# Expert tiles of 256 rows with stationary weights in a macaron MoE block

**Profiler page.** The page is one execution under the profiler, slowest core; times in us unless marked ns, Lnnn a source line. Parts: engine busy times, 40 slices in busy tenths (PEclk is TensorE's granted clock), DMA queues, the critical chain, the costliest instruction groups (busy, mean ns, idle before and its releaser), DMA issues. The chain is left out here.

```text
span 1025.6 us, 20449 instructions
## 1 busy us (share of the span) xinstructions
PE 881.1 (86%) x5453; PEld 712.2 (69%) x5453; DVE 683.7 (67%) x2412; ACT 577.1 (56%) x1768; POOL 629.3 (61%) x689
## 2 busy tenths in 40 slices
PE   4787678359999999569999999985799999996897
PEld 3676557348888888436776777774588888885786
DVE  6786756426666666347999998876366666663765
ACT  3324321036666666379988888751366666663332
POOL 3777777736666666470688887677266666664321
PEclk9698878769999999879999999997799999998999
DMA  9411111223333333150121211112233333322653
GB/s 241 149 48 45 45 45 45 65 69 92 87 92 90 90 91 84 58 158 22 48 78 56 76 38 43 35 43 64 73 89 90 90 91 88 93 80 84 180 155 104
DMA packets 110015, 84.91 MB, mean 83 GB/s; under 512 B 15314, under 2 KB 99412, under 8 KB 109908
## 3 DMA queue, kind: packets, MB, share of 16 engines
q1 hardware_dynamic: 92288, 48.69, 18.2%
q0 software_dynamic: 16896, 34.90, 10.1%
q10 hardware_dynamic: 724, 0.01, 0.0%
HBM read 42.88 MB, written 40.66 MB: 81 GB/s over the span
## 5 line engine op out<-in xcount | busy, mean ns | idle before, releaser
L794 POOL DMA_INDIRECT results<-YO,XS x272 | 260.6, 958 | 173.7 <-DVE YO L782 170.4
L774 DVE SCALAR_TENSOR_TENSOR H<-bank,XS,SG 128x256 f32<-128x256 f32 x272 | 131.6, 484 | 125.6 <-ACT SG L817 124.2
L868 PEld LDWEIGHTS bank<-WOE,HT 128*128 128x128 f32 x1088 | 142.8, 191 | 54.8 <-issue 54.5
L868 PE MATMUL bank<-WOE,HT 128*128 x1088 | 172.2, 281 | 2.3 <-ACT HT L821 2.3
L953 POOL DMA_INDIRECT pairs<-PAY,POS x128 | 135.6, 1060 | 58.9 <-issue 28.7
L817 ACT ACTIVATE SG<-bank,XS 128x256 f32<-128x256 f32 x272 | 129.2, 475 | 75.4 <-PE bank L856 75.4
L411 POOL DMA_INDIRECT pairs<-PAY,POS x128 | 128.2, 1002 | 57.8 <-issue 30.8
L821 ACT ACTIVATE HT<-bank 128x256 f32<-128x256 f32 x272 | 104.7, 385 | 58.9 <-PE bank L874 58.7
L854 PE MATMUL bank<-WEH,XSL 128*128 x272 | 131.8, 484 | 0.4 <-DVE XSL L786 0.4
L786 DVE TENSOR_TENSOR XSL<-bank,XSH 128x128 fp32r<-128x128 f32 x272 | 79.3, 291 | 49.0 <-ACT XSH L825 28.1
L856 PE MATMUL bank<-WEH,XSH 128*128 x272 | 109.2, 402 | 0.0
(11 more groups left out here) (198 smaller groups left out, 1803.4 us busy)
## 6 DMA issues: line engine op xcount, KB each, us to landing
XS<-pairs SPq DMA_DIRECT2D x272, 65.0 KB, 1.9
Y<-results SPq DMA_DIRECT2D x32, 256.0 KB, 3.2
YF<-results SPq DMA_DIRECT2D x32, 256.0 KB, 3.4
results<-YO,XS POOLq DMA_INDIRECT x272, 2.2
pairs<-PAY,POS POOLq DMA_INDIRECT x256, 2.4
out<-X SPq DMA_DIRECT2D x16, 256.0 KB, 2.4
pairs<-pad_rows SPq DMA_DIRECT2D x16, 65.0 KB, 2.6
stage<-L_ffn_w_in_eDF SPq DMA_DIRECT2D x1, 1024.0 KB, 11.1
```

What stands on the lines that cost most here:

```text
L774: dve.scalar_tensor_tensor(out=H[:, i % 2, :], in0=bank[2 + i % 2][:, F:2 * F], scalar=gate(i), in1=SG[:, i % 2, :], op0=ALU.mult, op1=ALU ...
L794: pool.indirect_dma_start(results, bass.IndirectOffsetOnAxis(ap=XS[:, u, AT_DEST:AT_DEST + 1].bitcast(U32), axis=0), YO[:, u, :], None).th ...
L868: mm = pe.matmul(bank[6 + i % 2][:, 0:D], HT[:, i % 2, c * P:(c + 1) * P], WOE[:, ds(e * FC * D + c * D, D)], start=(c == 0), stop=(c == F ...
```

**Old kernel.**

- time, median of 3: 1025.59 us
- profiled execution: own time / span: 1027.29 us / 1025.6 us
- mean granted TensorE clock (share of full): 0.926
- busy: PE / weight loads / VectorE / ScalarE / GpSimd: 881.1 / 712.2 / 683.7 / 577.1 / 629.3 us
- from 218 to 420 us (202 us of the first expert stage): PE / weight loads / VectorE / ScalarE / GpSimd busy: 202.00 / 169.77 / 129.82 / 137.44 / 126.16 us
- granted clock in that stretch: 0.99

**Reference program.**

```python
def ffn(x):                                    # 8192 tokens of 128
    scores = x @ router                        # [a, 8]
    gates = sigmoid(scores where in the top 2, else -inf).T
    routed_in = x[None] * gates[:, :, None]    # gate on the input
    mid = einsum('ead,edf->eaf', routed_in, w_in)
    sw = einsum('ead,edf->eaf', routed_in, w_swiglu)
    out = einsum('eaf,efd->ead', silu(mid) * sw, w_out)
    shared = (silu(x @ w_in_sh.T) * (x @ w_sw_sh.T)) @ w_out_sh.T
    return shared + out.sum(0)
x = x + 0.5 * ffn(layernorm(x))
x = x + attention(layernorm(x))
x = x + 0.5 * ffn(layernorm(x))
```

**Modification.** A tile has 256 rows, loaded as two halves of 128; 71 tiles (fixed, as many as 16384 pairs and 8 experts can need) replace 136 of 128 rows. ScalarE multiplies the rows by their gates (`XG`) ahead of the transposition. The up projections are computed transposed: chunks of 128 x 128 of the expert's weights are stationary, and the 256 rows move, so that `silu(.) * (.)` comes out as `HT` with no transposition of the hidden tile. VectorE copies the high and low weights of the tile's expert (1024 columns) to a fixed buffer `WX`, so that only this copy and the down products use the register offset. ScalarE takes over the halving from VectorE. Two indirect DMAs send a tile. Table, pad rows and the split weights are laid out accordingly.

```diff
-    CAP = N + P
+    CAP = N + 2 * P
-    XB = 16
-    NT = -(-(TOPK * T + E - 1) // SLOTS) * SLOTS
+    XB = 8
+    NT = TOPK * T // 2 + E - 1
...
                 def _(dve):
+                    no = Numbers(dve, "dve")
+                    no.ahead(0)
...
                             dve.wait_ge(k["e_silu"], done + i + 1)
-                            dve.scalar_tensor_tensor(out=H[:, i % 2, :], in0=bank[2 + i % 2][:, F:2 * F], scalar=gate(i),
-                                                     in1=SG[:, i % 2, :], op0=ALU.mult, op1=ALU.mult)\
+                            dve.wait_ge(k["e_up1"], done + i + 1)
+                            dve.tensor_tensor(HT[:, i % 2, :], bank[4 + i % 2][:, :], SG[:, i % 2, :], ALU.mult)\
                                .then_inc(k["e_hid"], 1)
...
-                            dve.tensor_scalar(YO[:, u, :], bank[6 + i % 2][:, 0:D], 0.5, None, ALU.mult)\
-                               .then_inc(k["e_out"], 1)
...
                             dve.wait_ge(k["xs_high"], done + i + 3)
-                            dve.tensor_tensor(XSL[:, i % 2, :], bank[i % 2][:, 0:P], XSH[:, i % 2, :].bitcast(F32),
+                            dve.tensor_tensor(XSL[:, i % 2, :], bank[i % 2][:, 0:2 * P], XSH[:, i % 2, :].bitcast(F32),
                                               ALU.subtract).then_inc(k["xs_low"], 1)
+                            e = no.expert(i + 2)
+                            dve.tensor_copy(WX[:, i % 2, :, :].rearrange("p h f -> p (h f)"),
+                                            WE[:, ds(e * 4 * F, 4 * F)]).then_inc(k["e_weights"], 1)
...
                 def _(pool):
                     for i in range(NT):
                         u = slot(i)
                         pool.wait_ge(k["e_out"], done + i + 1)
+                        for j in range(2):
+                            pool.indirect_dma_start(
+                                results, bass.IndirectOffsetOnAxis(ap=XS[:, u, j, AT_DEST:AT_DEST + 1].bitcast(U32), axis=0),
+                                YO[:, u, j, :], None).then_inc(y_sent[u], 16)
...
                 def _(act):
+                    def scale(i, j):
+                        if j == 0:
+                            act.wait_ge(xs_loaded[slot(i)], 16 * (turns(i) + 1))
+                        act.activation(XG[:, i % 2, j, :], XS[:, slot(i), j, 0:D], ACT.Copy,
+                                       scale=XS[:, slot(i), j, AT_GATE:AT_GATE + 1]).then_inc(k["xs_scaled"], 1)
+
+                    def high(i):
+                        act.wait_ge(k["xs_turned"], done + i + 1)
+                        act.activation(XSH[:, i % 2, :], bank[i % 2][:, 0:2 * P], ACT.Copy).then_inc(k["xs_high"], 1)
+
+                    def send(i):
+                        act.wait_ge(k["e_down"], done + i + 1)
+                        if turns(i):
+                            act.wait_ge(y_sent[slot(i)], 32 * turns(i))
+                        act.activation(YO[:, slot(i), :, :].rearrange("p j d -> p (j d)"), bank[6 + i % 2][:, 0:2 * D],
+                                       ACT.Copy, scale=0.5).then_inc(k["e_out"], 1)
+
+                    scale(0, 0)
+                    scale(0, 1)
                     for i in range(-2, NT + 1):
                         if 0 <= i < NT:
-                            act.wait_ge(k["e_up"], done + i + 1)
-                            act.activation(SG[:, i % 2, :], bank[2 + i % 2][:, 0:F], ACT.Silu, scale=gate(i))\
-                               .then_inc(k["e_silu"], 1)
+                            act.wait_ge(k["e_up0"], done + i + 1)
+                            act.activation(SG[:, i % 2, :], bank[2 + i % 2][:, :], ACT.Silu).then_inc(k["e_silu"], 1)
+                        if i + 3 < NT:
+                            scale(i + 3, 0)
+                        if i + 2 < NT:
+                            high(i + 2)
+                        if i + 3 < NT:
+                            scale(i + 3, 1)
                         if 0 <= i - 1 < NT:
-                            act.wait_ge(k["e_turned"], done + i)
-                            act.activation(HT[:, (i - 1) % 2, :], bank[4 + (i - 1) % 2][:, 0:F], ACT.Copy)\
-                               .then_inc(k["e_copied"], 1)
-                        if 0 <= i + 2 < NT:
-                            act.wait_ge(k["xs_turned"], done + i + 3)
-                            act.activation(XSH[:, i % 2, :], bank[i % 2][:, 0:P], ACT.Copy).then_inc(k["xs_high"], 1)
+                            send(i - 1)
...
                 def _(pe):
+                    def up(i):
+                        hi, lo = XSH[:, i % 2, :], XSL[:, i % 2, :]
+                        pe.wait_ge(k["xs_low"], done + i + 1)
+                        pe.wait_ge(k["e_weights"], done + i + 1)
+                        for g in range(2):
+                            for c in range(FC):
+                                w = slice(g * F + c * P, g * F + (c + 1) * P)
+                                ps = bank[2 + 2 * g + i % 2][:, c * 2 * P:(c + 1) * 2 * P]
+                                pe.matmul(ps, WX[:, i % 2, 1, w], hi, start=True, stop=False)
+                                pe.matmul(ps, WX[:, i % 2, 0, w], lo, start=False, stop=False)
+                                mm = pe.matmul(ps, WX[:, i % 2, 0, w], hi, start=False, stop=True)
+                            mm.then_inc(k[f"e_up{g}"], 1)
+
+                    def turn(i):
+                        pe.wait_ge(k["xs_scaled"], 2 * (done + i) + 2)
+                        for j in range(2):
+                            mm = pe.transpose(chunk(bank[i % 2], j), XG[:, i % 2, j, :], ident[:, :])
+                        mm.then_inc(k["xs_turned"], 1)
+
+                    def down(i):
+                        e = no.expert(i)
+                        pe.wait_ge(k["e_hid"], done + i + 1)
+                        if i >= 2:
+                            pe.wait_ge(k["e_out"], done + i - 1)
+                        for j in range(2):
+                            for c in range(FC):
+                                mm = pe.matmul(chunk(bank[6 + i % 2], j),
+                                               HT[:, i % 2, (2 * c + j) * P:(2 * c + j + 1) * P],
+                                               WOE[:, ds(e * FC * D + c * D, D)], start=(c == 0), stop=(c == FC - 1))
+                        mm.then_inc(k["e_down"], 1)
+
+                    no.ahead(0)
+                    for i in range(-2, NT + 1):
                         if 0 <= i < NT:
+                            up(i)
                             if i + 1 < NT:
-                                unpack(i + 1)
+                                no.ahead(i + 1)
+                        if i + 2 < NT:
+                            turn(i + 2)
                         if 0 <= i - 1 < NT:
+                            down(i - 1)
```

More of the change, by code:

```diff
@@ L50, in macaron @@
     assert D == P and S == W and FC == 2 and E == 8
-    CAP = N + P
+    CAP = N + 2 * P
     SLOTS = 8
-    XB = 16
-    NT = -(-(TOPK * T + E - 1) // SLOTS) * SLOTS
-    NW = NT // SLOTS
+    XB = 8
+    NT = TOPK * T // 2 + E - 1
+    NW = -(-NT // SLOTS)
+    NTAB = NW * SLOTS
     DUMMY = 8
-    assert NT - TOPK * T <= DUMMY
+    assert NTAB - TOPK * T // 2 <= DUMMY
     AT_DEST, AT_GATE = D, D + 1
@@ L72, in macaron @@
     out_t = out.rearrange("b (j p) d -> p (b j) d", p=P)
-    pairs = nc.dram_tensor("pairs", [E * CAP + DUMMY * P, ROW], F32).ap()
-    results = nc.dram_tensor("results", [PADS + (E + DUMMY) * P, D], F32).ap()
+    pairs = nc.dram_tensor("pairs", [E * CAP + DUMMY * 2 * P, ROW], F32).ap()
+    results = nc.dram_tensor("results", [PADS + (E + DUMMY) * 2 * P, D], F32).ap()
     results_t = results[0:PADS, :].rearrange("(k t p) d -> p k t d", k=TOPK, p=P)
@@ L91, in macaron @@
         XTR = sb("XTR", [P, N])
-        WEH = sb("WEH", [P, E * 2 * F], F32R)
-        WEL = sb("WEL", [P, E * 2 * F], F32R)
+        WE = sb("WE", [P, E * 4 * F], F32R)
         WOE = sb("WOE", [P, E * FC * D])
@@ L110, in macaron @@
         dest = sb("dest", [P, TOPK, T], I32)
-        pad_rows = sb("pad_rows", [P, E, ROW])
+        pad_rows = sb("pad_rows", [P, 2 * E, ROW])
         pad_at = sb("pad_at", [1, E], I32)
@@ L114, in macaron @@
         ints = sb("ints", [P, E * 2], I32)
-        tile_no = sb("tile_no", [1, NT])
+        tile_no = sb("tile_no", [1, NTAB])
         places = sb("places", [1, SLOTS])
         upto = sb("upto", [1, E, E])
-        tile_i = sb("tile_i", [1, NT], I32)
-        expert_of = sb("expert_of", [1, NT])
-        row_of = sb("row_of", [1, NT], I32)
+        tile_i = sb("tile_i", [1, NTAB], I32)
+        expert_of = sb("expert_of", [1, NTAB])
+        row_of = sb("row_of", [1, NTAB], I32)
         words_f = sb("words_f", [1, NW])
@@ L126, in macaron @@
         tee = sb("tee", [1, E, E])
-        tot_t = sb("tot_t", [1, 3, NT])
-        tbl_s = sb("tbl", [1, NT, E])
+        tot_t = sb("tot_t", [1, 3, NTAB])
+        tbl_s = sb("tbl", [1, NTAB, E])
```

(134 more changed lines are left out.)

13 lines of the change are left out of this document (4 added, 9 removed).

**Estimate beforehand.** TensorE was taken to bound both expert stages: 2.6 us per 256-row tile against 3.0, so 19 us less per stage, minus 3 us per stage for filling and draining; net about 32 us, giving 995 us, range 972 to 1026.

**After the run.** Run time went down by 3.3%.

The changed kernel takes 992.16 us (median of 9 runs, 987.83 to 996.65), the kernel before 1026.0 us in the same comparison (10 runs): a ratio of 0.9669, 95% interval 0.9645 to 0.9693. 995 us had been forecast, with a range of 972 to 1026.

The account below looks back on a forecast made before the run.

Parts of the forecast that it names:

- TensorE's pace: Expert stages: twelve up products 1.45 us, eight down passes 0.94, two transposes 0.2; 2.6 us per tile against 3.0.
- The weight loads: TensorE's up products: the more numerous weight loads seem to hide, as down passes with own loads follow after 0.117 us.
- VectorE: Expert stages, per tile: hidden product 0.69, low half 0.45, weight copy 0.7 to 1.2; 1.85 to 2.35 us, below 2.6.
- the two prices that were considered: VectorE's weight copy: 0.7 us at the 512-column cast's rate, or up to 1.2 at that of the 1024-column subtraction.
- The strongest way to a slower kernel: VectorE's copy at 1.2 us, also waiting 0.6 for GpSimd, sets 3.0 us per tile or more: about 1045 us; slower 0.15.
- The ends of the stages: Longer filling and draining (larger loads, copy before first product, two scatters behind the last) take back 3 us per stage.
- GpSimd within the stage: Expert stages: GpSimd's two scatters per tile need 1.9 us, against 2.6 for TensorE.

**Why the prediction was right.**

The kernel became faster by 34 us where 31 had been forecast, and for the reason that was given: TensorE sets the pace of the two expert stages, and the change takes the transpositions of the hidden tile away from it, four per 256 rows at 0.11 us. The runs show this from both sides. The kernel before without these transpositions, and with nothing else changed on TensorE, took 975.6 us against 1027.6; the changed kernel with four transpositions per tile put back took 1050.7 us against 989.5. 4 x 0.11 us x 71 tiles x 2 stages is 62 us, and 61.3 were measured. That this is more than the 34 us gained is also explained: the change pays for the saving with 142 half tiles in place of 136, longer filling and a longer tail, together 23 us, by which the kernel with the transpositions put back is slower than the kernel before. In its profile each stage is about 4 us longer between the first up product and the last product, 3 us in the filling (its added transpositions included) and 3.0 and 3.6 us in the tail.

Point by point:

- TensorE's pace. 2.6 us per tile of 256 rows had been worked out, against 3.0 for two tiles before; 2.55 was measured. From the first up product to the last product the stages became 22.6 and 25.4 us shorter, where 19 had been forecast. The twelve up products were put at 1.45 and are 1.52 or 1.44, the eight down passes at 0.94 and are 0.81 or 0.89, depending on which side 0.08 us at their border is counted.
- The weight loads. There are twice as many for the up products, and each is recorded with 0.19 us. The prediction read from the down products of the kernel before, which have a load for each pass and still follow each other every 0.117 us, that such loads hide. They do: the products of 256 columns start 0.12 us apart, half of the 0.23 us of a product of 512 columns before, so the extra loads cost nothing that can be seen. The Trainium skill, "TensorE: Matmul & The Clock Gate", section "The mechanism" (of Part 3), says in its list of what overlaps that weight loads overlap with running products only where they go to other row groups of the array. The opening of the same section also lets a load into a background weight buffer go ahead of running products. Here pairs of a load and a product of the full 128 rows start 0.12 us apart although a load is recorded with 0.19 us, so the measurement decides against the first and fits the second.
- VectorE. Its work was put at 1.85 to 2.35 us per tile and is 1.82; the weight copy runs at about the faster of the two prices that were considered (0.71 us for 1024 columns). That price, 0.7, was said to be the rate of a cast of 512 columns in 0.42 us, which by columns alone would give 0.83; the fixed part that 0.7 takes for granted was not stated. Most of VectorE's idle time ends with TensorE. The strongest way to a slower kernel, a copy of 1.2 us that also waits 0.6 us for GpSimd, didn't happen (no row of the kernel before shows such a wait); copies that take longer exist, but reach 0.93 us.
- The ends of the stages. This is the term that was mis-sized. All filling and draining was to take back 3 us per stage. In the profile of the changed kernel the way from the first load to the first up product grew by 2.2 and 1.8 us, and the tail from TensorE's last product to the next block's first load by 6.0 and 3.9 us (13.0 and 10.4 against 7.0 and 6.5): 8.2 and 5.7 us in place of 3. Most of the longer tail is no backlog: with four transpositions per tile put back GpSimd waits for results almost to the end, and the tail is still 10.0 us in both stages. At the end of a stage the last results come faster, 2.3, 2.3 and 1.2 us after one another, than GpSimd can send two scatters for each. With the scatters replaced by one plain transfer per tile the tail is 5.1 us in place of 10.4 and the kernel took 977.2 us against 989.5, with TensorE's pace unchanged.
- GpSimd within the stage. Two scatters were put at 1.9 us, from the busy time of one (0.96 us). But a scatter is followed by 0.30 us before the next can start, even when the next result is ready, so two need 2.54 us, against TensorE's 2.55. That GpSimd does not set the pace was right, by 0.01 us and not by 0.7. It leaves nothing to work off long scatters: in the stage where 42 of 142 scatters took over 1.0 us TensorE's part is 1.4 us and the tail 2.6 us longer than in the same stage of a second profile, where 2 did.

The forecast came out within 3 us because two errors nearly cancelled, and that is luck: TensorE gained 22.6 and 25.4 us per stage where 19 were forecast, and the ends took back 8.2 and 5.7 us where 3 were. The mechanism of the gain was not luck.

**What to carry to other kernels.**

Price an engine by the distance between the starts of its instructions when it runs without waiting, and not by their durations: products overlap and cost less than they last, while scatters have a gap and cost more. When the engine that sets the pace is made faster, compare its new pace with that of every other engine, gaps included; the next one may be only a hundredth behind. Price the end of a stage by what the other engines still have to do behind the last product, when the last results come faster than in the middle. Making a weight the stationary operand so that the product comes out in the layout that the next product wants saves the transpositions, but larger fixed tiles bring padding and longer ends, which here cost 23 of 61 us saved.

**What was not expected of the hardware.**

- An indirect scatter of 128 rows of 512 bytes keeps GpSimd for 0.95 to 0.97 us, and the next starts 0.30 us after its end at best, in every kernel here, whether or not its data waited. One plain transfer of 256 such rows, issued from the same engine, kept it for 0.71 us.
- VectorE's copies of 1024 columns within SBUF and GpSimd's scatters take longer when they meet at the wrong moment: a scatter then took up to 1.36 us in place of 0.97, a copy up to 0.93 us in place of 0.68. All 44 scatters of over 1.0 us in one profile overlap a copy, and none of the 125 that overlap no copy is so long. Without scatters the longest copy took 0.79 us. That the copy lengthens the scatter is read from the overlap; no run leaves the copies out. The Trainium skill, "GPSIMD Engine Reference", section "1. Specifications", says that GpSimd's SBUF interfaces are shared with VectorE and that VectorE's two-port modes contend with it. The trace agrees in that 19 of 71 copies in the first stage of one profile were long, but that the copy runs in such a mode no run shows. The traces add that it depends on the phase: copies that started in the first 0.2 us of a scatter made none longer than 1.0 us, and in the run with transpositions put back, where the copies start late in a scatter, no copy and no scatter was long.
- Which phase the two engines fall into differs between the two profiled executions of the same kernel: 42 long scatters in the first stage of one profile, 2 in the other, and a stage that is 4 us longer.
